# One ring of three PSUM banks for selections, turned maxima and maxima, and a reordered start

**Profiler page.** One profiled execution on the slowest core, in us unless ns is written; L12 is line 12 of the kernel. 1 busy time (PEld: TensorE's weight loads), 2 busy tenths in 40 slices (PEclk: granted clock), 3 DMA queues, 4 the chain that ended last, 5 costly groups with the idle time before them and its releaser, 6 DMA issues.

```text
span 984.5 us, 17746 instructions
## 1 busy us (share of the span) xinstructions
PE 844.6 (86%) x7045; PEld 430.0 (44%) x7045; DVE 684.8 (70%) x1534; ACT 549.6 (56%) x797; POOL 386.9 (39%) x411
## 2 busy tenths in 40 slices
PE   2699999999889878999988799989989897999655
PEld 1245555555555445555655333333333332333324
DVE  4777777776565557888898777777777744446597
ACT  3255555565666554545553366656657476678444
POOL 2334344442244452200010556565756540522654
PEclk9999999999999999999998799999999899999857
DMA  9000000001000000000000000000000000000001
GB/s 279 31 1 2 1 1 2 1 1 50 1 2 2 1 1 1 1 1 2 1 1 1 1 2 1 1 1 2 1 1 1 1 1 1 0 0 1 0 1 44
DMA packets 3905, 10.97 MB, mean 11 GB/s; under 512 B 1110, under 2 KB 1622, under 8 KB 3491
## 3 DMA queue, kind: packets, MB, share of 16 engines
q1 hardware_dynamic: 3824, 9.83, 3.1%
HBM read 8.78 MB, written 1.05 MB: 10 GB/s over the span
## 4 chain that ended last, share of the span: by engine, by line
PE 59%; DVE 21%; ACT 8%; issue 5%; POOL 5%; DMA 1%; SPq 0%; POOLq 0%; DVEq 0%; ACTq 0%
PE sum_bank L1585 13%; PE ring_bank L1503 10%; PE pair_bank L1362 8%; DVE Mneg L1067 7%; PE pair_bank L1536 6%; PE sum_bank L1362 4%; PE sel_bank L1362 4%; PE ring_bank L1362 4%; ACT probs L697 2%; POOL ex L491 2%; DVE stats L930 2%; ACT O L649 1%; PE ring_bank L1594 1%; POOL probs L558 1%; PE pair_bank L1766 1%
## 5 line engine op out<-in xcount | busy, mean ns | idle before, releaser
L1067 DVE TENSOR_REDUCE Mneg<-ring_bank 128x1 f16<-128x512 f32 (+3 forms) x576 | 313.0, 577 | 97.3 <-PE ring_bank L1503 59.6
L697 ACT ACTIVATE probs<-pair_bank 128x1024 f32<-128x1024 f32 (+2 forms) x256 | 240.4, 969 | 119.0 <-PE pair_bank L1536 54.1
L506 POOL TENSOR_TENSOR probs<-Kf,c 128x2048 f16<-128x2048 f16 (+1 forms) x32 | 68.8, 2151 | 179.3 <-DVE Kf L1058 118.1
L550 POOL TENSOR_TENSOR diag<-probs,seen 128x256 f32<-128x256 f32 x128 | 92.7, 729 | 95.2 <-ACT probs L697 94.2
L1503 PE MATMUL ring_bank<-stage,Qr 128*128 128x512 f16 x256 | 97.7, 402 | 28.0 <-DVE Mneg L1067 20.5
L1503 PE MATMUL ring_bank<-probs,Qr 128*128 128x77 f16 (+4 forms) x512 | 99.2, 256 | 20.3 <-DVE Mneg L1067 13.3
L1585 PE MATMUL sum_bank<-probs,Vone 128*9 128x128 f32 (+4 forms) x1024 | 90.3, 436 | 1.5 <-ACT probs L697 1.0
L483 POOL TENSOR_TENSOR rstd<-rstd,half 128x4 f32<-128x4 f32 x24 | 24.3, 1012 | 148.8 <-DVE rstd L942 148.6
L755 ACT ACTIVATE probs<-pair_bank 128x512 f32<-128x512 f32 x72 | 42.6, 594 | 62.3 <-PE pair_bank L1362 62.3
L1536 PE MATMUL pair_bank<-Qf,stage 128*128 128x512 f16 x256 | 76.6, 384 | 0.5 <-ACT probs L697 0.5
L506 POOL TENSOR_TENSOR stage<-Kf,c 128x2048 f16<-128x2048 f16 x16 | 57.6, 3600 | 45.2 <-PE sum_bank L1362 31.3
(11 more groups left out here) (279 smaller groups left out, 1704.7 us busy)
## 6 DMA issues: line engine op xcount, KB each, us to landing
stage<-w_split_dram SPq DMA_DIRECT2D x1, 2304.0 KB, 15.3
w<-w_down_dram SPq DMA_DIRECT2D x1, 1152.0 KB, 5.0
x<-x_in_dram SPq DMA_DIRECT2D x4, 256.0 KB, 3.8
out_dram<-x SPq DMA_DIRECT2D x4, 256.0 KB, 2.1
c<-k_dram SPq DMA_DIRECT2D x1, 641.0 KB, 6.2
diag<-pen_in_dram SPq DMA_DIRECT2D x1, 616.0 KB
w<-penT_in_dram SPq DMA_DIRECT2D x1, 616.0 KB
we<-w_slots_dram SPq DMA_DIRECT2D x1, 576.0 KB, 16.2
```

Of the source, the lines that this page charges most:

```text
L506: nc.gpsimd.tensor_tensor(alone_of(n)[:, :, 0:kw], Kf[:, n % 2, 0:kw].unsqueeze(1).to_broadcast([P, GH, kw]), c16[:, K_HEAD:K_HEAD + GH].u ...
L550: nc.gpsimd.tensor_tensor(diag[:, u], probs[:, u].rearrange("p (r c) -> p r c", r=2)[:, :, k * P:(k + 1) * P], seen[:].unsqueeze(1).to_bro ...
L697: nc.scalar.activation(probs[:parts, (i * units + u) % slots].rearrange("p (a b) -> p a b", a=2)[:, :, 0:width], pair[:, :, 0:width], ACT. ...
L1067: last_part = nc.vector.tensor_reduce(Mneg[:, i % 2, t:t + tiles, 32 * g + M_ROW], bank[:, c:c + tiles * w].rearrange("p (t k) -> p t k", ...
```

**Starting point.**

| what | value |
|---|---|
| time before, median of 3 (lowest to highest) | 990.3 us (987.46 to 997.22) |
| the profiled execution's own time | 986.61 us |
| its span | 984.5 us |
| TensorE busy with matmuls | 844.6 us (86%) |
| VectorE busy | 684.8 us (70%) |
| ScalarE busy | 549.6 us (56%) |
| GpSimd busy | 386.9 us (39%) |
| mean granted TensorE clock | 0.958 |
| chain that ended last, shares of the span | PE 59%, DVE 21%, ACT 8%, issue 5%, POOL 5%, DMA 1% |
| TensorE busy in the first 44 us | 18.80 us |
| TensorE busy from 150 to 250 us (first attention) | 91.92 us |
| TensorE busy from 560 to 620 us (third attention) | 55.49 us |

**Task.**

```python
x = x + _L0_attn_ref(_layernorm(x, axis=-1), ...)     # 16 heads of 8, ALiBi bias, causal softmax
x = x + _L0_xattn_ref(_layernorm(x, axis=-1), ctx_1024, ctx_1024, mask, ...)  # 77 keys, masked
x = x + _L0_ffn_ref(_layernorm(x, axis=-1), ...)      # shared expert + top 2 of 8 experts, SiLU, hidden 256
x = x + _L1_attn_ref(_layernorm(x, axis=-1), ...)     # softmax over all keys, then causal mask
x = x + _L1_xattn_ref(_layernorm(x, axis=-1), ctx_1024, ...)  # 3 rounds of slot attention with a GRU
x = x + _L1_ffn_ref(_layernorm(x, axis=-1), ...)      # block-quantised weights and activations, GELU

# one attention, for instance the first
scores = jnp.einsum('bhqd,bhkd->bhqk', q, k) / math.sqrt(D)
scores = scores + bias[None]
scores = jnp.where(causal[None, None], scores, -jnp.inf)
probs = jax.nn.softmax(scores, axis=-1)
out = jnp.einsum('bhqk,bhkd->bhqd', probs, v)
```

**Change tried.** There are three parts. First, `sel_bank` is gone; its bank becomes the third of `ring_bank`, and all selections (`qsel`, `ksel`) and turned maxima (`turn`) enter the ring's order. Which of the three banks a use gets is settled ahead of time by `bank_table`, a small reckoning with assumed holding times, and each bank has its own counting semaphore, `bank_free[k]`. The waits that guarded `sel_bank` (`qr_done`, `kf_done`, `qsel_ready`, `ksel_ready`, `mt_ready`, `qfin_done`) become waits on the bank or on the use itself. Second, the start's loads are put in another order: the first batch and the weights, the identity, `vec`, `qconst`, `c16`, the second batch; then, behind the bias rows and `keypos`, batches 2 and 3 and `seen`. The engines wait for fewer of them before the first products. Third, the norms: only that of batch 0 precedes the first transposes; that of batch 1 stands behind the first values, and those of batches 2 and 3 inside groups 0 and 1. In the late attention ScalarE also takes the selected keys ahead of the sums.

```diff
@@
+SELECTS_IN = {1: ("qsel", LATE), 3: ("ksel", LATE), 5: ("qsel", LATE + 1), 7: ("ksel", LATE + 1)}
+HOLD = {"issue": 0.3, "max": 0.65, "turn": 0.45, "out": 0.6, "select": 1.6, "other": 1.2}
...
+def first_norms(n, j):
+    return [("alibi", 2 + n)] if n < 2 and j == 2 else []
...
 def roots_in(n):
     ph, b, i = group_of(n)
+    if n in (1, 2):
+        return [("alibi", 1 + n)]
...
     def fill(n):
-        return sum((maxima_of(n, j) for j in range(4)), []) + maxima_of(n + 1, 0)
+        return sum((maxima_of(n, j) for j in range(4)), []) + maxima_of(n + 1, 0) + [("turn", n), ("qsel", n + 2)]
...
+            short = group_of(n)[0] == "cross"
             for j in range(4):
                 m, mj = (n + 1, j + 1) if j < 3 else (n + 2, 0)
-                if m < end:
-                    order += maxima_of(m, mj)
+                units = maxima_of(m, mj) if m < end else []
+                select = [("ksel", n + 2)] if j == int(short) and n + 2 < end else []
+                turn = [("turn", n + 1)] if j == 3 and n + 1 < end else []
+                if short:
+                    order += turn + units + select
+                else:
+                    order += units[:2] + select + turn + units[2:]
                 if j == 1 and n > first:
                     order.append(("out", n - 1))
                 order += batch_work(n, j)
+            if n + 3 < end:
+                order.append(("qsel", n + 3))
...
+def bank_table(order):
+    free, uses, engines = [0.0] * 3, [0] * 3, {"dve": 0.0, "act": 0.0}
+    bank, nth, now = {}, {}, 0.0
+    for use in order:
...
+            k = min(range(3), key=lambda i: free[i])
+        now = max(now + HOLD["issue"], free[k])
+        by_act = use[0] == "qsel" or (use[0] == "ksel" and use[1] >= GROUPS)
+        engine = "act" if by_act else "dve"
+        took = HOLD["select"] if by_act else HOLD.get(use[0], HOLD["other"])
+        engines[engine] = free[k] = max(engines[engine], now) + took
+        bank[use], nth[use] = k, uses[k]
+        uses[k] += 1
+    return bank, nth
...
-        sel_bank = ctx.enter_context(nc.psum_tensor("sel_bank", [P, 512], F32))
-        ring_bank = ctx.enter_context(nc.psum_tensor("ring_bank", [P, 2, 512], F32))
+        ring_bank = ctx.enter_context(nc.psum_tensor("ring_bank", [P, 3, 512], F32))
...
+        def wait_free(eng, use):
+            eng.wait_ge(bank_free[BANK[use]], NTH[use] + 1)
...
         def _(sp):
             sp.dma_start(bias_in[:], rows).then_inc(sm["row_in"], 16)
-            for b in range(B):
-                sp.dma_start(x[:, b], x_in[:, b]).then_inc(x_loaded[b], 16)
+            sp.dma_start(x[:, 0], x_in[:, 0]).then_inc(x_loaded[0], 16)
             sp.dma_start(stage[:, 0:W_CROSS], w_split[:, 0:W_CROSS]).then_inc(loaded[0], 16)
-            for dst, src in ((id32, k32[:, 0:P]), (seen, k32[:, P:2 * P]), (qconst, k32[:, 2 * P:]), (vec, vecs), (c16, k16)):
+            sp.dma_start(id32[:], k32[:, 0:P]).then_inc(sm["id_in"], 16)
+            for dst, src in ((vec, vecs), (qconst, k32[:, 2 * P:]), (c16, k16)):
                 sp.dma_start(dst[:], src).then_inc(sm["c_in"], 16)
+            sp.dma_start(x[:, 1], x_in[:, 1]).then_inc(x_loaded[1], 16)
...
             sp.dma_start(keypos[:], kj).then_inc(sm["k_in"], 16)
+            for b in range(2, B):
+                sp.dma_start(x[:, b], x_in[:, b]).then_inc(x_loaded[b], 16)
+            sp.dma_start(seen[:], k32[:, P:2 * P]).then_inc(sm["k_in"], 16)
...
             root("alibi", 0)
+            split(0)
+            pool.wait_ge(sm["c_in"], 48)
+            keys_alone(0)
             root("alibi", 1)
-            split(0)
-            root("alibi", 2)
-            pool.wait_ge(sm["c_in"], 80)
-            keys_alone(0)
             keys_alone(1)
-            root("alibi", 3)
...
             layer_norm("alibi", 0)
-            layer_norm("alibi", 1)
-            dve.wait_ge(sm["c_in"], 80)
+            dve.wait_ge(sm["c_in"], 48)
             nc.vector.tensor_copy(identb, ident16).then_inc(sm["wt_done"], 1)
             take(START[0])
             take(START[1])
-            layer_norm("alibi", 2)
             take(START[2])
-            dve.wait_ge(sm["k_in"], 16)
+            dve.wait_ge(sm["k_in"], 32)
             take_k(0)
             take(START[3])
+            layer_norm("alibi", 1)
             take_k(1)
-            layer_norm("alibi", 3)
...
                 asked.append(use)
-                pe.wait_ge(sm["a_free"], RING[use] + 1)
-                return ring_bank[:, RING[use] % 2]
+                if NTH[use]:
+                    pe.wait_ge(bank_free[BANK[use]], NTH[use])
+                return bank_of(use)
...
-                products(sel_bank[:], [(c16[:, K_QH + i * P:K_QH + (i + 1) * P], Qh[:, b]),
-                                       (c16[:, K_QL + i * P:K_QL + (i + 1) * P], Ql[:, b])], sm["qsel_ready"])
+                products(take_bank(("qsel", n)), [(c16[:, K_QH + i * P:K_QH + (i + 1) * P], Qh[:, b]),
+                                                  (c16[:, K_QL + i * P:K_QL + (i + 1) * P], Ql[:, b])], sm["a_ready"])
...
-                pe.wait_ge(sm["qr_done"], n + 1)
...
-                products(sel_bank[:, 0:kw], pairs, sm["ksel_ready"])
+                products(take_bank(("ksel", n))[:, 0:kw], pairs, sm["a_ready"])
...
                 if j == 0 and first == 0:
 
+                    freed("qsel", n)
                     pe.wait_ge(sm["alone_done"], n + 1)
...
                 freed("max", n, MAX_UNITS[group_of(n)[0]] - 1)
-
-                pe.wait_ge(sm["kf_done"], others)
+                bank = take_bank(("turn", n))
...
                 if n + 3 < end:
-
-                    pe.wait_ge(sm["qfin_done"], n + 2)
                     select_q(n + 3)
...
             bring(START[0])
             bring(START[1])
+            pe.wait_ge(sm["c_in"], 48)
             select_q(0)
             bring(START[2])
             select_k(0)
+            pe.wait_ge(sm["row_part"], 48)
             bring(START[3])
-            pe.wait_ge(sm["kf_done"], 1)
             select_q(1)
             select_k(1)
```

More of the change, by code:

```diff
@@ L168, in normals_in @@
         return [("slots", b - 1)] if b and (i, j) == (3, 0) else []
+    if n in (1, 2) and j == 1:
+        return [("alibi", 1 + n)]
     if (i, j) != (3, 2):
@@ L251, in steps @@
                 order += batch_work(n, j)
-        return order
-    order = START + fill(0) + steps(0) + [("out", LATE - 1)]
+            if n + 3 < end:
+                order.append(("qsel", n + 3))
+        return order
+    order = [START[0], START[1], ("qsel", 0), START[2], ("ksel", 0), START[3], ("qsel", 1), ("ksel", 1)]
+    order += fill(0) + steps(0) + [("out", LATE - 1)]
     for b in range(B):
@@ L257, in ring_order @@
             order += moe_work(b, e)
+            if b == B - 1 and e in SELECTS_IN:
+                order.append(SELECTS_IN[e])
     order += fill(LATE) + steps(LATE) + [("out", 3 * GROUPS - 1)]
@@ L260, in ring_order @@
     return order + [(what, "quant", n) for what, n in QUANT_RING]
+def bank_table(order):
+    free, uses, engines = [0.0] * 3, [0] * 3, {"dve": 0.0, "act": 0.0}
+    bank, nth, now = {}, {}, 0.0
+    for use in order:
+        if use == ("out", 3 * GROUPS - 1):
+            k = 1
+        elif use == ("tokens", "slots", 3):
+            k = 0
+        elif use[1] == "quant" and use[0] in ("input", "turned"):
+            k = 1 - QUANT_RING.index((use[0], use[2])) % 2
+        else:
+            k = min(range(3), key=lambda i: free[i])
[7 more added lines that the diff above has]
+    return bank, nth
 RING_ORDER = ring_order()
 RING = {use: k for k, use in enumerate(RING_ORDER)}
+BANK, NTH = bank_table(RING_ORDER)
+LAST_SIDE = [use for use in RING_ORDER if BANK[use] == 2][-1]
 HIGH = {use: k for k, use in enumerate(
@@ L397, in decoder, with bank_of @@
         x_loaded = [sem(f"x_loaded{b}") for b in range(B)]
+        bank_free = [sem(f"bank_free{k}") for k in range(3)]
+        def bank_of(use):
+            return ring_bank[:, BANK[use]]
+        def wait_free(eng, use):
+            eng.wait_ge(bank_free[BANK[use]], NTH[use] + 1)
         def slot_bank(b):
@@ L403, in side_bank @@
         def side_bank(b):
-            last = RING["tokens", "slots", 3] % 2
-            return (sel_bank[:], sum_bank[:], ring_bank[:, 1 - last], ring_bank[:, last])[b]
+            return (ring_bank[:, 2], sum_bank[:], ring_bank[:, 1], ring_bank[:, 0])[b]
         def wait_x(eng, ph, b):
@@ L613, in _ @@
             root("late", B - 1)
+            pool.wait_ge(sm["k_in"], 32)
             for n in range(LATE, 3 * GROUPS):
@@ L715, in step @@
                     exps(n, j)
+                    if j == 0 and n + 2 < end and group_of(n + 2)[0] != "alibi" and not crossing:
+                        take_k(n + 2)
                     if j == 0 and n not in (0, LATE):
                         take_sums(n - 1)
-                    if j == 0 and n + 2 < end and group_of(n + 2)[0] != "alibi" and not crossing:
```

(64 more changed lines are left out.)

90 lines of the change are left out of this document (43 added, 47 removed).

**Forecast.** The prediction saw the start bound by the c16 load and norms, the attentions by TensorE, stopping mainly for VectorE's row maxima. Start 4, ring 11, turn and selections 2, less 2 for late reads: 15 us, giving 975 us, range 961 to 986 us.

**After the run.** Run time went down by 4.1%.

| | before | after |
|---|---|---|
| median | 992.3 us (987.46 to 997.22, 4 runs) | 951.62 us (949.13 to 953.88, 4 runs) |
| ratio, 95% interval | | 0.9589 (0.9532 to 0.9646) |
| span of the profiled execution | 984.5 us | 951.7 us |
| TensorE busy | 844.6 us (86%) | 835.5 us (88%) |
| mean granted TensorE clock of the profiled execution | 0.958 | 0.953 |

The change makes the kernel 4.1% faster, nearly three times the 15 us that were forecast and outside the range. The two traces differ by 32.8 us, less than the medians' 40.7 us: the profiled execution of before, at 986.61 us, is one of its quicker ones.

A forecast was written before the change was run, and what follows sets the result against it.

The forecast's parts named there:

- the start: Start of the kernel: c16 lands 2 to 3 us earlier, norms leave the way of the first maxima; about 4 us gained.
- the ring's term: Attentions: a third bank lets TensorE run one product further ahead, recovering 40% of 28 us of waits for maxima, 11 us.
- The reads by ScalarE: Shared banks: a selection that ScalarE reads late now holds a bank of the ring; 2 us lost.
- strongest case for a loss: All 48 groups: slow ScalarE reads of selections stop the maxima behind them; 0.4 us apiece beyond the gain, about 995 us.
- The moved norms: Groups 0 and 1: moved norms cost VectorE the same work there, where perhaps 1 or 2 us come back.
- The turn and the selections: Attentions: the turn (8.4 us) keeps most of its wait, selections behind Qf (3.3 us) lose theirs; together about 2 us gained.

**Why the prediction was wrong.**

**The main cause of the gain is the third bank for the row maxima, together with ScalarE's earlier read of the selected keys that keeps the shared banks moving.** The four combinations were run, all with the new start:

| | keys read after the sums | keys read before the sums |
|---|---|---|
| two banks for maxima, one for selections and turns | 988.71 us | 983.75 us |
| three banks shared by all | 965.67 us | 951.62 us |

The third bank is worth 23 us with the old order on ScalarE and 32 us with the new one; the order is worth 5 us with the old banks and 14 us with the shared ones. The old start with everything else new took 952.90 us, so the start is worth about 1 us in the end, less than these runs can tell from nothing. The parts add up to the 40 us: 5 for the order by itself, 32 for the bank on top of it, and the rest, 988.71 against 992.3 us, within the spread of the runs.

In the third attention the traces of the same four kernels show how much the two parts need each other. From the finished queries (Qf) of its first group to those of its last, in us (246.07 in the kernel before):

| | keys read after the sums | keys read before the sums |
|---|---|---|
| two banks for maxima, one for selections and turns | 246.10 | 242.95 |
| three banks shared by all | 238.79 | 224.41 |

The bank alone gives 7.3 us there, the order alone 3.2 us, both together 21.7 us.

**That the attentions hold most of the gain was right; the size of the ring's term was wrong, and this is the step that failed.** The forecast took TensorE to be nearly always busy in the attentions, added up the waits that one line of the list names for TensorE's matmuls on the row maxima (33.8 us, of which 11.2 us in the third attention), and let a third bank win back 40% of what lay outside the start: 11 us, of which 4.5 us in the third attention. The third bank measured 23 to 32 us, and the third attention gained 21.7 us.

That one line was the wrong measure in both directions. Part of what it holds the third bank didn't touch: three of its waits, of 2.5 us each, stand at the ends of batches, where VectorE works out the norm for the next stage before it reads the maxima, and after the change they are still there at 2.9 us each. And most of what went is not in it. TensorE's idle time in the stage fell by 13.6 us, from 24.5 to 10.9 us, while this line lost 2.5 us, from 11.7 to 9.2 us; the rest stood under other names (the projections' readers, ScalarE's exponentials) or in 30 gaps of 0.14 us, two in nearly every group, too short for the list to print. Another 8.1 us were booked as busy time, which fell from 221.56 to 213.50 us for the same matmuls: a 512-column matmul is recorded as 379 ns long, but the next can start 216 ns after it, so up to 163 ns of a wait are hidden behind the matmul before. The Trainium skill, "Trainium Kernel Development and Optimization", Performance Expectations, says that matmul busy time is a bad measure of the distance to the roofline because matmuls are pipelined; the trace agrees: 8.1 us of busy time went while the matmuls stayed the same.

Three readings of the trace of before would have shown it. The first is the time from one matmul's start to the next. In a plain group of the third attention the second and the tenth of the 16 maxima started 519 ns after the matmul ahead of them; with three banks it is 216 ns, the distance without a wait. For the tenth these are the rows before and after (start us, us); the second of the pair starts 216 ns behind the first:

```profile
690.82 0.59 PE L1536 MATMUL pair_bank<-Qf,stage 128*128 128x512 f16 x2
691.55 0.39 PE L1503 MATMUL ring_bank<-stage,Qr 128*128 128x512 f16 x1
```

```profile
669.07 0.59 PE L1596 MATMUL pair_bank<-Qf,stage 128*128 128x512 f16 x2
669.50 0.38 PE L1564 MATMUL ring_bank<-stage,Qr 128*128 128x512 f16 x1
```

Two waits of 0.30 us and one of some 0.5 us behind the output's transposes make up 1.1 of the 1.34 us by which a plain group became shorter. The other 0.2 us stand ahead of one block of value sums, which TensorE started 0.67 us after the matmul ahead of it and now starts 0.44 us after; that part goes with ScalarE's order, since with two banks and the new order it is 0.31 us. The second is the waits of the weight loads, which overlap the matmuls and so idle earlier. In the stretch of the third attention the kernel before has

```profile
PEld ring_bank L1503 <- DVE Mneg L1067: 58.5, 121, 2.7
```

and the kernel after

```profile
PEld ring_bank L1564 <- DVE Mneg L1129: 15.6, 29, 3.0
```

where the matmuls' own line falls from 11.7 to 9.2 us. The true 21.7 us lie between what the two lines lost, 2.5 us and 43 us. The third is the chain through a single group: VectorE's reading of the maxima makes 13.9% of it before, about 2.1 of 15.2 us, and none after.

**The mechanism was named in part only.** The forecast had the third bank help while a projection's readers hold another. Such waits were there, 3.2 us of the list in the third attention, and they went. Most of the waiting sat elsewhere, in every group: at the seams of its four steps the last maximum of one step and the first two of the next come close behind each other, and with two banks the third of such a run must wait until VectorE has read the first, 0.69 us. When VectorE read half the columns, 427 ns, two banks gave a period of 14.00 us against 14.80 us with whole readings and 13.83 us with three banks. How the three banks are given out made no difference between the two ways tried: in strict turn the kernel took 952.04 us. The Trainium skill, "Perfetto Trace Analysis", Matmuls, has the rule that independent matmul groups should rotate through different banks so that the reading of one overlaps the next group's matmuls; the runs agree, and add that two banks were too few at 0.69 us of reading where three products come in a run.

**The reads by ScalarE were priced as a loss of 2 us, and the line that prevents the loss was passed over.** The forecast's strongest case for a loss was that selections read late would stop the maxima behind them. That mechanism is real: with ScalarE's old order in the shared banks TensorE waits 12.7 us for the keys in the third attention, 1.0 us in each of 13 groups, and the kernel takes 965.67 us. The change moved the reading of the keys ahead of that of the sums, which the description of it mentioned and the sum left out; with it the list of waits has none on the keys left in that stage, and 0.4 us on the queries.

**The start was forecast at 4 us and is worth about 1 us.** Its first part was as forecast or better: the first transposes came 2.65 us earlier and the first finished queries 8.3 us, 6.2 us of them by the loads and norms: so much was left with the maxima on two banks again. The moved norms were put at 1 to 2 us; in groups 1 and 2 they cost 3.2 us, and the lower clock another 1.5 us in the profiled execution. By the fourth group the lead over the old start is down to 1.9 us, and it went in the cross attention, in the trace at least, to the lower clock again: two stretches there took 1.6 us longer each, at a mean granted clock of 0.75 against 1.00 with the old start.

**The turn and the selections** were forecast right: the turn's wait stayed (8.4 to 8.8 us), that on the finished queries (3.3 us) went.

**What to carry to other kernels.**

Don't read the waits of a pipelined TensorE off its idle time alone: take the time from start to start, the weight loads' waits and the chain through one period of the loop, since a wait counts as busy for as long as the matmul before it is on record (163 ns at 512 columns here), and gaps of 0.14 us were not in the list at all. A product with few buffers is limited by runs: count how many come between two of the reader's visits, and if it is one more than the buffers, the reader's time stands in the chain once a run: three times in a group here, at a cost of 0.3 to 0.5 us each. Before buffers with different readers are shared, move each reader as early as its data allow, because the latest reader now holds up everyone: here the same swap of two reads was worth 3 to 5 us with separate banks and 14 us with shared ones.

**What the runs showed that was not expected.**

The first attention, too, held a wait that no list showed at its size: groups 2 to 14 won 0.1 to 0.65 us each by the third bank, and from group 3 on they were back to within 0.01 us of their old periods without it. The executions of the kernel before that were timed beside the experiments had a granted clock of 0.940 to 0.958 and those of the kernel after 0.953 to 0.962; as the profiled execution of before stands at the upper end, 0.958, this goes with the 8 us by which the medians differ more than the two traces, but no trace of another execution shows it.
